# 63 gathers per image instead of 64, and the rows of the 64th column moved by SyncE

## The chip, the cores and the metric

The kernel runs on one core of a Trainium2 chip: TensorE (PE in the profile), VectorE (DVE), ScalarE (ACT), GpSimd (POOL) and SyncE (SP), each with an instruction queue of its own, held together by semaphores alone. The time is device microseconds of one execution; the kernel before has a median of 2766.53 us over three runs (2763.98 to 2769.66).

## The reference

A batch of 32 images passes through a patch tokenizer (49 tokens, to which 77 text tokens are joined, so 126 in all), an attention, a mixture of 32 experts, a second attention, and at last the layer that this change is about: a memory of 128 x 128 = 16384 rows, looked up by product keys. For each token 8 heads pick 8 rows each, 64 rows in all.

```python
def _L1_ffn_ref(queries, Wq, bq, keys, w_down_embed, w_up_embed):
    ...
    sub_scores = jnp.einsum('nhcf,hcef->nhce', qh, keys)
    s, idx = jax.lax.top_k(sub_scores, K)
    all_scores = (s[:, :, 0, :, None] + s[:, :, 1, None, :]).reshape(-1, H, K * K)
    all_idx = (idx[:, :, 0, :, None] * E + idx[:, :, 1, None, :]).reshape(-1, H, K * K)
    best_s, best_pos = jax.lax.top_k(all_scores, K)
    indices = jnp.take_along_axis(all_idx, best_pos, axis=-1)
    w_down = w_down_embed[indices]
    w_up = w_up_embed[indices]
    x = jnp.einsum('nd,nhkd->nhk', q_tok, w_down)
    x = jax.nn.gelu(x)
    vals = x * jax.nn.softmax(best_s, axis=-1)
    out = jnp.einsum('nhk,nhkd->nd', vals, w_up)
    return out.reshape(N, T, D)
...
h = h + _L1_ffn_ref(_layernorm(h, axis=-1), L1_ffn_Wq, L1_ffn_bq, L1_ffn_keys, ...)
```

## The kernel before

The images are worked on in 16 pairs. Tokens lie on the partitions (126 of 128), and a pair's two images beside each other in the free dimension. The work on a pair has three parts: `a` (tokenizer and first attention), `b` (experts, second attention, and the choice of the memory's rows) and `e` (the memory itself). A turn of the loop on TensorE, ScalarE and VectorE works on three pairs at once: `e` of one pair, `b` of the next, `a` of the one after, and the last pieces (`z`) of the pair before. The order of the pieces on each engine is written out by hand in SCHEDULE; a name such as `e_dots3b` is a piece of the part `e`. Pieces that begin with `x` work on the indices and weights of the second image of the pair that `e` has in hand.

The memory's rows are fetched by GpSimd. `w_down` and `w_up` are joined, so that a row has 256 numbers, 1 KB. One indirect DMA (L379), called a gather here, fetches one row for each of 128 partitions by a column of `idx`, an array of 128 x 2 x 64 indices; only 126 partitions have a token, and in the last two all indices are 0. So a pair takes 2 x 64 gathers. Sixteen make a quarter; a pair has eight quarters, k = 0 to 7, four for each image, and `ring` has four slots of one quarter. Before a quarter POOL waits until TensorE has used up the one that was in its slot (`up_mm`), and before the first quarter of an image also for its indices (`idx_ready`).

A quarter is used in this way. `e_dots` on VectorE (L1196) multiplies each of the 16 rows' first halves with the token's query and sums up, in two parts of eight rows, then forms the argument of the gelu; ScalarE takes the tanh; `e_values` forms the weights; ScalarE scales the second halves by them (L865); `e_up` on TensorE (L696) sums these. Of the eighth quarter all this is done at the start of the next turn (`z_dots7a`, `z_dots7b`, ...). `e_back` turns the sum round, and VectorE adds it to the stream (`y`), which SyncE stores (L402).

The indices come from `b_keys` (L1091, L1102), `b_best` and `b_rows` on VectorE, which leave them as floats in `idxf` (L1149); `indices` (L1178) turns them into integers. For the first image of the next pair this is at the end of a turn (`b_best0b`, `b_idx0`), for the second image in the middle of the next (`x_best1b`, `x_softmax`, `x_idx1`). SyncE's program is short: per turn the loads of a later pair's patches (L390) and text (L395) and two stores.

## Time and profile before

| | |
|---|---|
| median of the runs shown | 2766.53 us |
| the profiled execution's own time | 2763.25 us |
| its span | 2761.4 us |
| POOL busy | 1948.1 us, 71% |
| DVE busy | 1831.6 us, 66% |
| PE busy | 1773.7 us, 64% |
| ACT busy | 1139.0 us, 41% |
| gathers | 2048, 951 ns each |
| what the gathers move | 268.57 MB, 33.3% of 16 DMA engines |
| mean granted clock of TensorE | 0.74 |

The span is what the trace covers; the execution's own time is 1.85 us more. An engine's share is its busy time over the span, and none is above 71%, so shares alone don't tell the bound; the rows further down do. Times in rows are microseconds from the start of the span.

### The profile page before, as it was taken

Reading aid. Unit: us, or ns where it says so; the run is one execution under the profiler, and the core shown is the slowest. Engines: PE = TensorE matmul, PEld = TensorE weight load, DVE = VectorE, ACT = ScalarE, POOL = GpSimd, SP = SyncE. Lnnn points to the kernel's source line nnn. Section 1 sums busy time; section 2 is a strip of 40 time slices with the busy share of each in tenths; the row PEclk is TensorE's granted clock in tenths of the full one; section 3 lists DMA queues with packets and bytes.
Section 4 is the critical chain, followed back from the end, with each engine's and each line's share of the span. In section 5 each row is a group of like instructions: output and inputs, shape, how many; then the busy total and the mean of one; then the engine's idle time right before and its main releaser. Section 6 shows DMA issues by size and latency. Waiting matters only on the chain.

```text
span 2761.4 us, 44035 instructions
## 1 busy us (share of the span) xinstructions
PE 1773.7 (64%) x10656; PEld 1491.4 (54%) x10656; DVE 1831.6 (66%) x10580; ACT 1139.0 (41%) x3507; POOL 1948.1 (71%) x2052
## 2 busy tenths in 40 slices
PE   5967485765848677574858668485866848574312
PEld 3746364654746565464746557474655637464211
DVE  2567676767767666776766677676667768673621
ACT  1315334462533436353344635344453534444222
POOL 0037777777777777777777777777777777777775
PEclk9968687776868677686867767686877768775655
DMA  2013333333333333333333333333333333333332
GB/s 117 6 55 106 107 111 105 113 105 112 105 107 110 104 113 105 112 105 107 110 104 113 105 112 105 107 110 107 111 105 112 105 106 106 106 105 106 105 106 84
DMA packets 108610, 285.51 MB, mean 103 GB/s; under 512 B 33728, under 2 KB 40224, under 8 KB 108192
## 3 DMA queue, kind: packets, MB, share of 16 engines
q0 software_dynamic: 98304, 268.57, 33.3%
q1 hardware_dynamic: 10144, 15.45, 1.6%
q14 instruction: 141, 1.16, 0.1%
q8 instruction: 21, 0.34, 0.1%
HBM read 281.81 MB, written 2.06 MB: 103 GB/s over the span
## 4 chain that ended last, share of the span: by engine, by line
POOL 48%; issue 20%; DVE 19%; PE 9%; DMA 2%; ACT 1%; DVEq 0%; POOLq 0%; SPq 0%; ACTq 0%
POOL s_ring L379 48%; PE ps L427 7%; DVE s_i L1102 5%; DVE s_s L1091 4%; DVE s_ring L1196 3%; DMA s_ring<-rows,s_idx 2%; DVE s_bpos L1121 1%; DVE s_h L1061 1%; ACT s_prob L784 1%; DVE s_best L1116 1%; PE ps L696 1%; DVE s_picked L1147 1%; PE ps L559 1%; DVE s_sums L1110 0%; PE ps L432 0%
## 5 line engine op out<-in xcount | busy, mean ns | idle before, releaser
L379 POOL DMA_INDIRECT s_ring<-rows,s_idx x2048 | 1947.9, 951 | 796.5 <-issue 790.4
L696 PE MATMUL ps<-s_w_tok,s_ring 126*128 126x126 f32 x2048 | 394.8, 363 | 390.6 <-ACT s_ring L865 390.4
L865 ACT ACTIVATE s_ring<-s_ring,s_val 126x128 f32<-126x128 f32 x2048 | 616.5, 396 | 51.5 <-DVE s_val L1219 51.5
L1196 DVE CUSTOM_DVE_ANT_0 s_ring<-s_ring,ps 126x128 f32<-126x128 f32 x2048 | 440.5, 282 | 278.4 <-DMA s_ring<-rows,s_idx 270.8
L696 PEld LDWEIGHTS ps<-s_w_tok,s_ring 126*128 126x128 f32 x2048 | 338.6, 194 | 431.7 <-ACT s_ring L865 421.9
L1061 DVE SCALAR_TENSOR_TENSOR s_h<-ps,s_wmoe,s_h 126x128 f32<-126x128 f32 x1024 | 287.8, 343 | 105.1 <-PE ps L427 77.3
L819 ACT ACTIVATE s_hidT<-ps 128x504 f32<-128x504 f32 x256 | 151.4, 591 | 447.9 <-PE ps L427 447.9
L427 PE MATMUL ps<-s_hnTB,s_w_moe 128*128 128x252 f32 x1024 | 299.8, 420 | 0.0
L427 PEld LDWEIGHTS ps<-s_w_moe,s_hidT 128*126 128x126 f32 x2048 | 270.4, 195 | 40.9 <-issue 24.8
L427 PE MATMUL ps<-s_w_moe,s_hidT 128*126 128x128 f32 x2048 | 279.4, 281 | 11.6 <-DVEq L1067 10.5
L427 PE MATMUL ps<-s_w_pk,s_qhT 64*126 64x128 f32 x1024 | 98.0, 354 | 182.8 <-DVE s_i L1102 182.0
L427 PEld LDWEIGHTS ps<-s_hnTB,s_w_moe 128*128 128x128 f32 x1024 | 195.0, 212 | 27.7 <-issue 10.7
L427 PEld LDWEIGHTS ps<-s_w_pk,s_qhT 64*126 64x126 f32 x1024 | 86.0, 255 | 192.7 <-DVE s_i L1102 190.6
L856 ACT ACTIVATE s_gt<-s_gu 126x16 f32<-126x16 f32 x128 | 29.4, 230 | 387.5 <-DVE s_gu L1208 387.5
L427 PEld LDWEIGHTS ps<-s_vA,s_probT 126*126 126x126 f32 x1024 | 176.7, 274 | 1.9
L850 ACT ACTIVATE s_ez<-s_ez 126x64 f32<-126x64 f32 x32 | 8.2, 256 | 409.8 <-DVE s_ez L1159 409.8
L427 PE MATMUL ps<-s_vA,s_probT 126*126 126x17 f32 x1024 | 176.2, 325 | 0.0
L784 ACT ACTIVATE s_prob<-ps,s_nmx 126x126 f32<-126x126 f32 x512 | 135.1, 414 | 82.3 <-DVE s_nmx L999 82.3
L1196 DVE DVE_READ_ACCUMULATOR2_ANT s_xd<- 126x1 f32 x2048 | 168.4, 82 | 0.0
L559 PE MATMUL ps<-s_w_tok,s_prob 126*126 126x126 f32 x512 | 104.2, 351 | 95.4 <-ACT s_prob L784 95.4
L559 PEld LDWEIGHTS ps<-s_w_tok,s_prob 126*126 126x126 f32 x512 | 75.5, 179 | 125.6 <-ACT s_prob L784 121.8
L1102 DVE FIND_INDEX8 s_i<-s_s,ps 126x8 uint32<-126x128 f32 x512 | 136.6, 290 | 0.0
(137 smaller groups left out, 2246.9 us busy)
## 6 DMA issues: line engine op xcount, KB each, us to landing
s_ring<-rows,s_idx POOLq DMA_INDIRECT x2048
s_patches<-patches SPq DMA_DIRECT2D x16, 294.0 KB, 3.1
s_w_moe<-pack_moe SPq DMA_DIRECT2D x1, 4128.0 KB, 15.8
out<-s_y SPq DMA_DIRECT2D x32, 63.0 KB
s_h<-txt SPq DMA_DIRECT2D x16, 77.0 KB
s_w_pk<-pack_pk SPq DMA_DIRECT2D x1, 1032.0 KB, 18.4
s_w_at<-pack_at SPq DMA_DIRECT2D x1, 777.5 KB, 6.3
s_w_tok<-pack_tok SPq DMA_DIRECT2D x1, 742.0 KB, 4.2
```

Of the source, the lines that this page charges most:

```text
L379: pool.indirect_dma_start(ring[:, k % SLOTS, r, :], None, rows, bass.IndirectOffsetOnAxis(ap=idx[:, k // HQ, col:col + 1], axis=0),).then_ ...
L427: return pe.matmul(out_, lhsT, rhs, start=start, stop=stop)
L559: last = pe.transpose(ps[0:S, b, h * S:(h + 1) * S], prob[:, b * HB + h, :], ident[0:S, 0:S])
L696: last = pe.matmul(ps[0:D, 7, j * S:(j + 1) * S], ring[0:S, k % SLOTS, r, D:2 * D], ident[0:S, 0:S], start=k % HQ == 0 and r == 0, stop=k ...
L784: last = act.activation(prob[:, g, :], ps[0:S, g // HB, (g % HB) * S:(g % HB + 1) * S], ACT.Exp, bias=nmx[n][:, g:g + 1])
L819: act.activation(hidT[:, n % 2, :, :, :].rearrange("p e j s -> p (e j s)"), bank(HID_BANKS[n % 2], 128, EG * 2 * S), ACT.Relu).then_inc(hi ...
L856: act.activation(gt[:, k % 2, :], gu[:, k % 2, :], ACT.Tanh).then_inc(gt_sb.sem, 1)
L865: last = act.activation(row, row, ACT.Copy, scale=val[:, k % 2, r:r + 1])
L1061: dve.scalar_tensor_tensor(h1[:, j, :], ps[0:S, m % 2, col:col + D], wmoe[:, j, e:e + 1], h1[:, j, :], ALU.mult, ALU.add).then_inc(c.sem, 1)
L1091: dve.max(s8[:, j, h, half, :], scores).then_inc(c.sem, 1)
L1102: last = dve.max_index(i8[:, j, h, half, :], s8[:, j, h, half, :], scores)
L1196: dve.tensor_tensor_reduce(out=row, in0=row, in1=qcur[:, k // HQ, :], scale=1.0, scalar=0.0, op0=ALU.mult, op1=ALU.add, accum_out=xd[:, b, ...
```

## The change

Per image 63 columns are gathered instead of 64. The two partitions without a token, 126 and 127, get the indices of the 64th column: partition 126 those of tokens 0 to 62, partition 127 those of tokens 63 to 125, one per gather. So the 63 gathers fetch all of the 64th column's rows, but in the wrong partitions, one row beside the other. After each quarter SyncE moves them by two DMAs to `moved_rows`, where each lies in its token's partition. They are read as the 16th row of an image's last quarter, which has 15 gathers.

To bring an index to another partition, VectorE multiplies the 64th column with a table that has a one where a token's place in its half is (`nth`), and TensorE adds two products: the 63 columns times the identity, and that product times a table of the two partitions (`lane`). `indices` reads the sum in PSUM.

SyncE's program is written anew: `serve` has the same loads and stores as before, with the moves between them. POOL waits before each quarter also for the moves out of the slot's former quarter (`moved`), and VectorE before the second part of an image's last quarter for the moves of all four. The transposed outputs of a pair's two images now share one place in PSUM.

```diff
+LANES, HALFTOK = 128, S // 2
+GCOLS = KPT - 1
+def gathers_of(k):
+    return QK - 1 if k % (QUARTERS // 2) == QUARTERS // 2 - 1 else QK
...
-        b_q a_pTa b_k a_pTb a_pva a_pvb b_v b_scoresa b_scoresb e_up1a e_up1b e_up2a b_pTa b_pTb b_pva
+        b_q a_pTa x_spread1 b_k a_pTb a_pva a_pvb b_v b_scoresa b_scoresb e_up1a e_up1b e_up2a b_pTa b_pTb b_pva
...
+            "lane": (S, LANES), "nth": (S, GCOLS)},
...
-        idx = sb("idx", [128, 2, KPT], U32)
+        idx = sb("idx", [LANES, 2, GCOLS], U32)
+        moved_rows = sb("moved_rows", [S, 2, 2 * D])
+        idx_ps = ps[0:LANES, 6, 3 * D:3 * D + 2 * GCOLS].rearrange("p (j c) -> p j c", j=2)
+        def row_of(k, r):
+            if r < gathers_of(k):
+                return ring[0:S, k % SLOTS, r, :]
+            return moved_rows[:, k // (QUARTERS // 2), :]
...
+                    pool.wait_ge(moved[k % SLOTS].sem, moved[k % SLOTS].at(pair, 2 * 16 * (k // SLOTS)))
+                    pool.sem_inc(passed_pool, 1)
-                    for r in range(QK):
+                    for r in range(gathers_of(k)):
...
+            def move(pair, k):
+                j, n, at = k // HQ, gathers_of(k), (k % HQ) * QK
+                if k % HQ == 0:
+                    sp.wait_ge(up_mm.sem, up_mm.at(pair - 1, (j + 1) * HQ))
+                    sp.sem_inc(passed_sp, 1)
+                sp.wait_ge(gathered[k % SLOTS].sem, gathered[k % SLOTS].at(pair, 16 * n * (k // SLOTS + 1)))
+                for half in range(2):
+                    sp.dma_start(moved_rows[half * HALFTOK + at:half * HALFTOK + at + n, j, :],
+                                 ring[S + half:S + half + 1, k % SLOTS, 0:n, :]
+                                 ).then_inc(moved[k % SLOTS].sem, 16)
...
+            def serve(pair, ahead=None, first=False):
+                if ahead is not None:
+                    load_patches(ahead)
+                move(pair, 0)
+                if not first:
+                    store(pair - 1, 1)
+                for k in range(1, HQ + 1):
+                    move(pair, k)
+                store(pair, 0)
+                move(pair, HQ + 1)
+                if ahead is not None:
+                    load_txt(ahead)
+                move(pair, HQ + 2)
+                move(pair, HQ + 3)
...
+            def spread(j):
+                def lanes(pair):
+                    pe.wait_ge(idxf_sb.sem, idxf_sb.at(pair, j + 1))
+                    mm(idx_ps[:, j, :], ident[0:S, :], idxf[:, j, 0:GCOLS], True, False)
+                    mm(idx_ps[:, j, :], W("pk", "lane"), tail[:, j, :], False, True).then_inc(idx_mm.sem, 1)
+                return lanes
...
+                    dve.tensor_scalar(tail[:, j, :], W("pk", "nth"), idxf[:, j, GCOLS:KPT], None, ALU.mult
+                                      ).then_inc(idxf_sb.sem, 1)
...
-                dve.tensor_copy(idx[0:S, j, :], idxf[:, j, :]).then_inc(idx_ready[j].sem, 1)
+                dve.wait_ge(idx_mm.sem, idx_mm.at(pair, j + 1))
+                dve.tensor_copy(idx[:, j, :], idx_ps[:, j, :]).then_inc(idx_ready[j].sem, 1)
...
+                    if part == 1 and gathers_of(k) < QK:
+                        for n in range(SLOTS):
+                            dve.sem_inc(passed_dve, 1)
+                            dve.wait_ge(moved[n].sem, moved[n].at(pair, 2 * 16 * (k // SLOTS + 1)))
```

SyncE's program, one turn of its loop before: `s_h` is where the text goes, `out` the result; the semaphores are those of the pieces named above.

```order
L390 ISA [waits xT_mm]
L390 DMA s_patches<-patches 128x588
L395 ISA [waits h1_sb]
L395 DMA s_h<-txt 77x2x128
L401 ISA
L402 ISA [waits y_sb]
L402 DMA out<-s_y 126x128
L401 REGISTER_ALU
L402 ISA [waits y_sb]
L402 DMA out<-s_y 126x128
```

The second half of the same turn now, from the fifth quarter on; for every quarter stand a wait for its gathers and two moves.

```order
L433 REGISTER_ALU [waits up_mm]
L435 DMA s_moved_rows<-s_ring 16x1x256 [waits gathered0]
L435 DMA s_moved_rows<-s_ring 16x1x256
L440 ISA
L441 ISA [waits y_sb]
L441 DMA out<-s_y 126x128
L435 DMA s_moved_rows<-s_ring 16x1x256 [waits gathered1]
L435 DMA s_moved_rows<-s_ring 16x1x256
L422 ISA [waits h1_sb]
L422 DMA s_h<-txt 77x2x128
L435 DMA s_moved_rows<-s_ring 16x1x256 [waits gathered2]
L435 DMA s_moved_rows<-s_ring 16x1x256
```

The store of the first image stands between the moves of the fifth and the sixth quarter, and the text load between those of the sixth and the seventh.

VectorE's program where the second image's indices are made (`x_best1b`, `x_softmax`, `x_idx1`), before:

```order
L1149 SCALAR_TENSOR_TENSOR s_idxf<-s_picked 126x64 [waits steps_x]
L1152 REGISTER_ALU
L1159 TENSOR_TENSOR s_ez<-s_best 126x64 [waits steps_x]
L1165 TENSOR_REDUCE s_esum<-s_ez 126x8 [waits val_sb,ez_sb]
L1166 REGISTER_ALU
L1167 RECIPROCAL s_esum<-s_esum 126x8 [waits steps_x]
L1168 REGISTER_ALU
L1169 TENSOR_TENSOR s_wcur<-s_ez,s_esum 126x64 [waits steps_x]
L1171 REGISTER_ALU
L1178 CAST s_idx<-s_idxf 126x64 [waits gathered3,steps_x]
```

And now, with the multiplication by `nth` and the wait for TensorE:

```order
L1217 SCALAR_TENSOR_TENSOR s_idxf<-s_picked 126x64 [waits steps_x]
L1220 REGISTER_ALU
L1224 TENSOR_SCALAR s_tail<-s_w_pk,s_idxf 126x63 [waits steps_x]
L1230 TENSOR_TENSOR s_ez<-s_best 126x64
L1236 TENSOR_REDUCE s_esum<-s_ez 126x8 [waits val_sb,ez_sb]
L1237 REGISTER_ALU
L1238 RECIPROCAL s_esum<-s_esum 126x8 [waits steps_x]
L1239 REGISTER_ALU
L1240 TENSOR_TENSOR s_wcur<-s_ez,s_esum 126x64 [waits steps_x]
L1242 REGISTER_ALU
L1250 CAST s_idx<-ps 128x63 [waits idx_mm,gathered3,steps_x]
```

The softmax steps now follow the added operation, and the conversion reads PSUM behind TensorE's semaphore.

TensorE's program at the same place now; the two rows of 128x63 are the added ones (`x_spread1`), ahead of them stand the transposes `a_pTa`, behind them `b_k`.

```order
L619 MATMUL ps<-s_w_tok,s_prob 126x126 [waits exp_sb0]
L619 MATMUL ps<-s_w_tok,s_prob 126x126 x3
L750 REGISTER_ALU
L487 MATMUL ps<-s_idxf,s_w_tok 128x63 [waits idxf_sb]
L487 MATMUL ps<-s_tail,s_w_pk 128x63
L701 ISA
L487 MATMUL ps<-s_hnTB,s_w_at 128x252 [waits qk_sb1]
L487 MATMUL ps<-s_hnTB,s_w_at 128x252
```

All that stands behind the two rows now waits for VectorE's indices too.

## Rows read from the trace of the kernel before

**Rows 1.** Groups of instructions, POOL: busy us, mean ns, idle us before, by releaser

```profile
L379 POOL DMA_INDIRECT s_ring<-rows,s_idx x2048 | 1947.9, 951 | 796.5 <-issue 790.4 <-DVE s_idx L1178 4.6 <-PE ps L696 1.5
```

**Rows 2.** Timeline, POOL: start us, us, instruction, idle before and its releaser

```profile
173.36 1.08 POOL L379 DMA_INDIRECT s_ring<-rows,s_idx  x1 [172.91 <-issue]
...
1457.54 0.95 POOL L379 DMA_INDIRECT s_ring<-rows,s_idx  x1 [0.30 <-issue]
1458.79 0.95 POOL L379 DMA_INDIRECT s_ring<-rows,s_idx  x1 [0.30 <-issue]
...
2743.89 0.95 POOL L379 DMA_INDIRECT s_ring<-rows,s_idx  x1 [0.30 <-issue]
```

**Rows 3.** Timeline, DVE: looks at gathered quarters

```profile
938.07 0.29 DVE L1196 CUSTOM_DVE_ANT_0 s_ring<-s_ring,ps 126x128 f32<-126x128 f32 x1 [0.50 <-DMA s_ring<-rows,s_idx]
...
1419.90 0.29 DVE L1196 CUSTOM_DVE_ANT_0 s_ring<-s_ring,ps 126x128 f32<-126x128 f32 x1 [2.50 <-DMA s_ring<-rows,s_idx]
...
1460.21 0.29 DVE L1196 CUSTOM_DVE_ANT_0 s_ring<-s_ring,ps 126x128 f32<-126x128 f32 x1 [5.86 <-DMA s_ring<-rows,s_idx]
...
1461.88 0.28 DVE L1196 CUSTOM_DVE_ANT_0 s_ring<-s_ring,ps 126x128 f32<-126x128 f32 x1
```

**Rows 4.** Timeline, DVE and POOL: second image's conversion and first gather, three pairs

```profile
409.12 0.20 DVE L1178 CAST s_idx<-s_idxf 126x64 uint32<-126x64 f32 x1
...
414.26 0.95 POOL L379 DMA_INDIRECT s_ring<-rows,s_idx  x1 [0.30 <-issue]
...
733.24 0.20 DVE L1178 CAST s_idx<-s_idxf 126x64 uint32<-126x64 f32 x1
...
735.88 0.95 POOL L379 DMA_INDIRECT s_ring<-rows,s_idx  x1 [0.30 <-issue]
...
1535.86 0.20 DVE L1178 CAST s_idx<-s_idxf 126x64 uint32<-126x64 f32 x1
...
1539.13 0.95 POOL L379 DMA_INDIRECT s_ring<-rows,s_idx  x1 [0.30 <-issue]
```

**Rows 5.** Timeline, PE and DVE, 1531 to 1545 us

```profile
1531.47 0.76 PE L559 MATMUL ps<-s_w_tok,s_prob 126*126 126x126 f32 x4 [0.38 <-ACT s_prob L784]
1534.00 2.05 PE L427 MATMUL ps<-s_hnTB,s_w_at 128*128 128x252 f32 x4 [1.78 <-ACT s_qT L749]
...
1534.19 0.22 DVE L1149 SCALAR_TENSOR_TENSOR s_idxf<-s_picked 126x64 f32<-126x64 f32 x1
1534.56 0.23 DVE L1159 TENSOR_TENSOR s_ez<-s_best 126x64 f32<-126x64 f32 x1
1535.11 0.22 DVE L1165 TENSOR_REDUCE s_esum<-s_ez 126x8 f32<-126x64 f32 x1 [0.32 <-ACT s_ez L850]
...
1544.41 0.26 DVE L1006 RECIPROCAL s_rden<-ps 126x16 f32<-126x16 f32 x1 [2.06 <-PE ps L427]
```

**Rows 6.** Timeline, PE and DVE, 1433 to 1448 us

```profile
1433.81 1.22 PE L427 MATMUL ps<-s_w_at,s_oT 128*126 128x128 f32 x4
1434.82 2.61 PE L696 MATMUL ps<-s_w_tok,s_ring 126*128 126x126 f32 x16
...
1439.47 0.22 DVE L1149 SCALAR_TENSOR_TENSOR s_idxf<-s_picked 126x64 f32<-126x64 f32 x1
...
1447.61 0.40 DVE L1016 TENSOR_TENSOR s_h<-s_h,ps 126x256 f32<-126x256 f32 x1
```

**Rows 7.** SyncE: last store's issue, wait for its landing; L390's loads to landing

```profile
2759.41 0.32 SPq L402 DMA_DIRECT2D out<-s_y  x1
...
SPq L421 <- DMA out<-s_y: 1.3, 1, 1.3
...
DMA to landing us min/median/max: 2.8/3.1/9.3
```

**Rows 8.** Timeline, DVE, before the first gather

```profile
171.80 0.23 DVE L1149 SCALAR_TENSOR_TENSOR s_idxf<-s_picked 126x64 f32<-126x64 f32 x1
172.06 0.20 DVE L1178 CAST s_idx<-s_idxf 126x64 uint32<-126x64 f32 x1
```

More of the change, by code:

```diff
@@ L331, in fusion_program @@
         idx_ready = [signal(f"idx_ready{n}", 1) for n in range(2)]
-        gathered = [signal(f"gathered{n}", 2 * 16 * QK) for n in range(SLOTS)]
+        idxf_sb = signal("idxf_sb", 2)
+        idx_mm = signal("idx_mm", 2)
+        gathered = [signal(f"gathered{n}", 2 * 16 * gathers_of(n)) for n in range(SLOTS)]
+        moved = [signal(f"moved{n}", 2 * 2 * 16, credit=2 * 2 * 16) for n in range(SLOTS)]
         gu_sb = signal("gu_sb", QUARTERS)
@@ L386, in _, with load_patches @@
         def _(sp):
-            def load(pair):
+            def load_patches(pair):
                 sp.wait_ge(xT_mm.sem, xT_mm.at(pair, 0))
@@ L392, in load, with load_txt @@
                              ).then_inc(patches_in.sem, 16)
+            def load_txt(pair):
                 sp.wait_ge(h1_sb.sem, h1_sb.at(pair, 0))
@@ L412, in _ @@
             sp.dma_start(packed["pk"][:, :], packs["pk"]).then_inc(loaded["pk"].sem, 16)
-            load(1)
-            load(2)
-            with sp.Fori(3, PAIRS) as pair:
-                load(pair)
-                store(pair - 3)
+            for pair in (1, 2):
+                load_patches(pair)
+                load_txt(pair)
+            serve(0, 3, first=True)
+            with sp.Fori(4, PAIRS) as ahead:
+                serve(ahead - 3, ahead)
             for pair in range(PAIRS - 3, PAIRS):
-                store(pair)
+                serve(pair)
+            store(PAIRS - 1, 1)
             for j in range(2):
@@ L863, in scaled @@
                     for r in range(part * HK, (part + 1) * HK):
[L864 removed]
+                        row = row_of(k, r)[:, D:2 * D]
                         last = act.activation(row, row, ACT.Copy, scale=val[:, k % 2, r:r + 1])
@@ L1192, in dots @@
                     b = k % 2
-                    dve.wait_ge(gathered[k % SLOTS].sem, gathered[k % SLOTS].at(pair, 16 * QK * (k // SLOTS + 1)))
+                    dve.wait_ge(gathered[k % SLOTS].sem,
+                                gathered[k % SLOTS].at(pair, 16 * gathers_of(k) * (k // SLOTS + 1)))
+                    if part == 1 and gathers_of(k) < QK:
+                        for n in range(SLOTS):
+                            dve.sem_inc(passed_dve, 1)
+                            dve.wait_ge(moved[n].sem, moved[n].at(pair, 2 * 16 * (k // SLOTS + 1)))
                     for r in range(part * HK, (part + 1) * HK):
-                        row = ring[0:S, k % SLOTS, r, 0:D]
+                        row = row_of(k, r)[:, 0:D]
                         dve.tensor_tensor_reduce(out=row, in0=row, in1=qcur[:, k // HQ, :], scale=1.0, scalar=0.0,
```

45 lines of the change are left out of this document (24 added, 21 removed).

## The prediction

> **What bounds the kernel now.** First the groups of instructions on POOL. One group does everything: 2048 gathers, 0.95 us busy each, with 796.5 us of idle time ahead of them, nearly all put down to "issue" and almost none to another engine [rows 1]. Of that idle time 172.9 us is one piece, the start-up. Then POOL's timeline: the first gather starts at 173.36, the last at 2743.89, so 2047 steps take 2570.5 us, 1.256 us each [rows 2]. Between two neighbours it is 1.25 us, also where one pair of images ends and the next begins [rows 2]: the waits that stand there cost nothing, as POOL's sequencer passes them while the gather ahead is still busy. So from 173 us to the end the time is a count of gathers, and VectorE, ScalarE and TensorE follow. In VectorE's timeline each first look at a gathered quarter that had to wait shows how far ahead VectorE was: 0.5 to 2.5 us at the sixth quarter of a pair and 5.9 us at the eighth, pair after pair [rows 3].
>
> One feedback is close. The indices of a pair's second image are made in the turn that begins when the last quarter of the pair before has landed, and POOL needs them 64 gathers into that turn. The conversion to integers (L1178) ends 4.94, 2.44 or 3.07 us before POOL's first gather of that image in three of the pairs [rows 4]. Over all 16: 4.9 in five, 4.3 in three, 3.1 in two, 2.4 in four, above 20 in the last two. How much of it is needed shows at the start, where POOL really stood waiting: the conversion ends at 172.26, the gather starts at 173.36 [rows 2, 8]. So 1.1 us of lead is used up by the hand-over, and the true spare time is 1.3 to 3.8 us.
>
> **The change part by part.** The sum is made against the profiled execution, 2763.25 us with a span of 2761.4; the median of the runs shown, 2766.53, is 3.28 us above it.
>
> Gathers: one fewer per image, 32 in all, at 1.25 us of POOL's time [rows 2]: **-40.0 us**. Each still fetches 128 rows. POOL's added wait per quarter stands in the same place as the one on up_mm, which costs nothing [rows 2]; I take 0, and as the upper bound the 0.30 us of issue that each gather shows, 128 times, 38 us.
>
> Start: between the indices as floats and their conversion now stand one more VectorE operation (0.2 us, as L1178) and two TensorE products into 128 x 63, with nothing beside them. An operation of that size starts 0.26 us before the next here [rows 8], and four products into 126 x 128 took 1.22 us [rows 6]. That is 0.26 + 2 x 0.30 + two hand-overs of 0.2: **+1.3 us**, between 0.9 and 1.6.
>
> The move. VectorE reads column 64 only in the second half of a pair's fourth and eighth quarter, and there waits for the moves of all four quarters of that image; those of the first three landed 20 us and more before. At the fourth quarter VectorE comes long after the landing: until the last two pairs its timeline has no wait for a gather there. At the eighth it stands waiting for the gather and starts at once, 1460.21; the second half began at 1461.88, 1.67 us later [rows 3]. SyncE sees the gather at the same moment and issues two transfers of 15 rows. Issuing one takes 0.32 us, and a 63 KB store is complete 1.3 us after that [rows 7]. So the second move lands 0.32 + 0.32 + 1.3 = 1.95 us after the gather at least. The upper bound is the loads of 294 KB, 3.1 us to landing, 3.45 with the issue ahead [rows 7]. So VectorE waits w = 0.3 to 1.8 us; not below zero, as nothing is taken from its queue. A move is nearer in size to the store, plus VectorE's own wake-up, 0.3 us at such waits [rows 5]: I take **w = 0.8**.
>
> Both moves read one partition each, 126 and 127. The Trainium skill (SBUF — State Buffer, "Door 1: The DMA port swizzle") gives a transfer about 27 GB/s for each SBUF port that its partitions reach, and puts both of these on one port; by that figure 2 x 15 KB take an estimated 1.1 us there, w would be near 1.4 and the sum below -29 us, 2737. No row here shows a transfer out of a single partition.
>
> Behind this wait stand the rest of that quarter and the next layers of two later pairs, all the way to the second image's indices. The feedback loop is so lengthened by w and by 0.25 us (the added VectorE operation; TensorE's two products lie beside the softmax steps from 1534.56 to 1535.86 [rows 4, 5]). It is shortened by the one gather that the second image loses, 1.25 us, while POOL's own turn is shortened by two, 2.5. A pair therefore loses max(0, w + 0.25 + 1.25 + 1.1 - slack) = max(0, 3.4 - slack): 0.96 us in the four pairs at 2.44, 0.34 in the two at about 3.07, nothing in the others: **+4.5 us**. With w = 0.3 it is 1.8, with w = 1.8 it is 10.7; if only 0.3 us of lead were needed, 0.
>
> Order on TensorE: the second image's products stand after the first transposes, ending at 1532.2, and before the product that began at 1534.00 [rows 5]. They wait for the indices at 1534.4 + 0.25 and hold the queue up to about 1535.3, so what follows, up to VectorE's L1006 that waits for it 2.06 us [rows 5], comes 1.3 us later. The cover is VectorE's wait at the later quarters [rows 3]. The first image's products wait until 1439.9 for the indices [rows 6]; queued behind them are the sums of the fifth quarter, which ran at 1434.82 [rows 6] and are needed by POOL at 1458.79 [rows 2]: hidden by some 16 us. In SyncE's queue the moves of the seventh quarter now stand behind the text load, which waits for L1016 until 1448.0 [rows 6]; they are read only after 1460.
>
> End: the last eighth quarter has the same wait with nothing behind it, w: **+0.8 us**.
>
> Sum: -40.0 + 1.3 + 4.5 + 0.8 = -33.4. That is 2729.9 us for the profiled execution, and on the scale of the median **2733 us**. With the bounds of w and of the start: 2729.5 to 2740.5.
>
> **The rivals.**
> A: the hand-over needs no such lead or the moves land at the lower bound, and POOL never waits: -40.0 + 1.2 + 0.4 = -38.4, **2728**. For it: the conversion ends ahead of POOL in every pair [rows 4]. Against it: the 1.1 us at the start [rows 2, 8].
> B: VectorE's turn becomes the bound. Tightest waits 0.5 + 5.9 = 6.4 us [rows 3]. Gone from them: 2.5 (fewer gathers), 0.8 (w), 0.5 (two operations), 1.3 (TensorE's queue), 0.3 (a hand-over at the fourth quarter). 1.0 is left. Were the added costs twice as large, 1.9 would be missing in pairs like that one; with 1 us lost in each of 14 pairs it is -40.0 + 14 + 2 = -24, **2743**. Against it: other pairs have 2 us more [rows 3].
> C, the slower side: the moves land late. With slacks summing to 53.6 us over the 14 pairs, the loss is 14 w + 14 x 2.6 - 53.6, and with start and end the total is 15 w - 55.9. It turns positive at w = 3.7, when the moves land 5.4 us after the gather. With 6.5 us, w = 4.8: +16, **2783**. For it: one load took 9.3 us [rows 7]; against it: the median is 3.1 for 294 KB.
> D: the wait added to each quarter costs POOL what the gather saves: -40.0 + 38 + 2 = 0, **2766**. Against it: the pitch of 1.25 us across such waits [rows 2].
>
> **How the numbers follow.** The forecast gets 0.53, A 0.25, B 0.12, C 0.06, D 0.04. What counts as no change is within 0.2%, 5.5 us. Forecast, A and B are faster: 0.90; D is the same: 0.04; C slower: 0.06. The range runs from A less a microsecond of scatter, 2727, past B to 2752; C and D stay outside. The likeliest case alone holds 2729 to 2741.
>
> **What would show it.** POOL: 2016 gathers, first start near 174.7, pitch still 1.25. At the first gather of the second image, gaps of up to 1 us put down to L1250, the conversion's new line, in some pairs: none in A, 3 us and more in C, and 0.3 us at every quarter's start in D. VectorE: a wait of 0.3 to 1.8 us, for the moves, within the eighth quarter and none in the fourth; the wait of 5.9 us smaller, and gone in B. SyncE: 256 moves, two per quarter, complete about 2 to 3 us after the gather. Wrong would be a pitch other than 1.25, or a bound on another engine.

## The result, and the profile after

The changed kernel takes **2756.72 us** (median of 5 runs, 2753.23 to 2757.27) against 2766.53 us for the kernel before in the same comparison: ratio 0.996, 95% interval 0.9949 to 0.9971. That is faster by 0.4%, about 10 us. The forecast was 2733 with a range of 2727 to 2752, so the time lies outside the range and the gain is less than a third of what was promised (33.5 us).

The profiled execution took 2753.23 us, 10.02 us less than the one before. The group of gathers in the kernel after, and the chain of work that ended last (shares of the span by engine), after and then before:

```profile
L404 POOL DMA_INDIRECT s_ring<-rows,s_idx x2016 | 1917.7, 951 | 815.2 <-issue 809.7
...
DVE 28%; POOL 27%; PE 21%; issue 18%; DMA 4%; ACT 1%; DVEq 1%; SPq 0%; POOLq 0%; ACTq 0%
```

```profile
POOL 48%; issue 20%; DVE 19%; PE 9%; DMA 2%; ACT 1%; DVEq 0%; POOLq 0%; SPq 0%; ACTq 0%
```

There are 2016 gathers of the same 951 ns as in [rows 1], but POOL's idle time ahead of them has grown by 18.7 us, and POOL holds 27% of the chain where it held 48%: VectorE and TensorE together now hold half of it. POOL's timeline (start us, us, instruction, idle before and its releaser) shows where it stands still. These are its first gather, the first gather of the ninth pair (called pair 8, counting from 0), the step from that pair's first image to its second, and the last gather:

```profile
174.55 1.08 POOL L404 DMA_INDIRECT s_ring<-rows,s_idx  x1 [174.09 <-issue]
...
1454.80 0.95 POOL L404 DMA_INDIRECT s_ring<-rows,s_idx  x1 [0.31 <-issue]
...
1531.42 0.95 POOL L404 DMA_INDIRECT s_ring<-rows,s_idx  x1 [0.30 <-issue]
1532.67 0.95 POOL L404 DMA_INDIRECT s_ring<-rows,s_idx  x1 [0.30 <-issue]
1536.01 0.94 POOL L404 DMA_INDIRECT s_ring<-rows,s_idx  x1 [2.39 <-issue]
1537.26 0.94 POOL L404 DMA_INDIRECT s_ring<-rows,s_idx  x1 [0.30 <-issue]
...
2732.36 0.95 POOL L404 DMA_INDIRECT s_ring<-rows,s_idx  x1 [0.30 <-issue]
```

The pitch is still 1.25 us, at the start of quarters too, apart from single steps 0.1 to 0.5 us longer that both kernels have (11.9 us in all after, 11.8 before). One place is new: from 1532.67 to 1536.01, ahead of the second image's first gather, the step is 3.34. That gap of 2.09 us over the pitch stands in the middle of 11 pairs, 1.48 in pair 1 and 2.72 in pair 10, and no pair before has one. The 16 steps together lose 27.21 us. With that the result adds up:

| | us |
|---|---|
| first gather starts later (174.55 for 173.36) | +1.19 |
| 32 gathers fewer at 1.25 | -40.0 |
| gaps at the second image's first gather | +27.21 |
| other small differences of the pitch | +0.07 |
| last gather to the end (20.87 for 19.36) | +1.51 |
| sum, and measured | -10.02 |

So the gathers went as promised, and 27 of the 40 us were lost again as a wait for the second image's indices, the feedback loop for which the prediction had charged 4.5.

**What makes the loop longer.** VectorE's two looks at the eighth quarter (the halves of z_dots7) in the kernel after, which answer to 1460.21 and 1461.88 in [rows 3], and then SyncE's issues of the two moves of a quarter (x2 is both moves, us is both together), first for a quarter of 16 rows, then for that eighth quarter, which has 15:

```profile
1456.62 0.29 DVE L1274 CUSTOM_DVE_ANT_0 s_ring<-s_ring,ps 126x128 f32<-126x128 f32 x1 [4.96 <-DMA s_ring<-rows,s_idx]
...
1460.27 0.29 DVE L1274 CUSTOM_DVE_ANT_0 s_ring<-s_ring,ps 126x128 f32<-126x128 f32 x1 [1.90 <-DMA s_moved_rows<-s_ring]
```

```profile
1417.16 1.16 SPq L435 DMA_DIRECT2D s_moved_rows<-s_ring  x2
...
1456.61 1.70 SPq L435 DMA_DIRECT2D s_moved_rows<-s_ring  x2
```

The second half starts 3.65 us after the first instead of 1.67, of which 1.90 is the wait for the moves (it is 1.46 to 2.0 us in the pairs looked at; 29.4 us in 17 waits in all). SyncE needs 1.70 us to issue the two moves of 15 rows, and VectorE starts 1.96 us after the second issue ended.

The rest is seen by following the same six VectorE instructions in a pair of before in which POOL had most time in hand (pair 13, first gather at 2262.35) and in pair 8 of after (first gather at 1454.80): the end of the eighth quarter's GELU argument (s_gu), the router (s_el), the first expert sum (s_h), the choice of the second image's rows (s_sums, then s_idxf), the conversion (s_idx). First before, then after:

```profile
2262.35 0.94 POOL L379 DMA_INDIRECT s_ring<-rows,s_idx  x1 [0.31 <-issue]
...
2267.80 0.18 DVE L1208 TENSOR_TENSOR s_gu<-s_gb,s_xd 126x16 f32<-126x16 f32 x1
...
2275.72 0.20 DVE L1027 TENSOR_SCALAR s_el<-s_el 126x64 f32<-126x64 f32 x1 [2.06 <-ACT s_el L811]
...
2284.18 0.35 DVE L1061 SCALAR_TENSOR_TENSOR s_h<-ps,s_wmoe,s_h 126x128 f32<-126x128 f32 x1 [0.88 <-PE ps L427]
...
2325.86 0.67 DVE L1110 TENSOR_TENSOR s_sums<-s_s 126x512 f32<-126x512 f32 x1
...
2335.85 0.23 DVE L1149 SCALAR_TENSOR_TENSOR s_idxf<-s_picked 126x64 f32<-126x64 f32 x1
...
2337.53 0.20 DVE L1178 CAST s_idx<-s_idxf 126x64 uint32<-126x64 f32 x1
```

```profile
1462.54 0.18 DVE L1286 TENSOR_TENSOR s_gu<-s_gb,s_xd 126x16 f32<-126x16 f32 x1
...
1470.59 0.20 DVE L1095 TENSOR_SCALAR s_el<-s_el 126x64 f32<-126x64 f32 x1 [1.80 <-ACT s_el L879]
...
1479.97 0.35 DVE L1129 SCALAR_TENSOR_TENSOR s_h<-ps,s_wmoe,s_h 126x128 f32<-126x128 f32 x1 [1.81 <-PE ps L487]
...
1522.76 0.69 DVE L1178 TENSOR_TENSOR s_sums<-s_s 126x512 f32<-126x512 f32 x1
...
1532.72 0.22 DVE L1217 SCALAR_TENSOR_TENSOR s_idxf<-s_picked 126x64 f32<-126x64 f32 x1
...
1534.66 0.23 DVE L1250 CAST s_idx<-ps 128x63 uint32<-128x63 f32 x1
```

| stretch | before, pair 13 | after, pair 8 | longer by |
|---|---|---|---|
| pair's first gather to s_gu | 5.45 | 7.74 | 2.29 |
| to the router | 7.92 | 8.05 | 0.13 |
| to the first expert sum | 8.46 | 9.38 | 0.92 |
| to the choice of rows | 41.68 | 42.79 | 1.11 |
| to the indices as floats | 9.99 | 9.96 | -0.03 |
| to the conversion | 1.68 | 1.94 | 0.26 |
| sum | 75.18 | 79.86 | 4.68 |

The first stretch and the added VectorE step make 2.5 of the 4.68 us: the wait for the moves delays the second half by 1.98, the last quarter was ready 0.26 later behind the pair's first gather than in pair 13 of before, and the step costs 0.26. Two more are lost in the first layers' expert steps, which the change does not touch. There the stretch from 8 to 52 us behind the pair's first gather shows what differs. The columns are: window, its length, busy us of PE, PEld, DVE, ACT and POOL with counts, the granted clock of TensorE (1.00 is 2.4 GHz, 0.50 is 1.2 GHz), DMA share, GB/s. First pair 13 of before, then pair 8 of after:

```profile
2270.35:2278.35 8.00, 6.61 (x27) 4.89 (x28) 4.05 (x22) 4.43 (x15) 6.12 (x7) 0.50 0.37 110
2278.35:2282.35 4.00, 4.00 (x16) 2.86 (x16) 2.57 (x15) 0.00 (x0) 2.84 (x3) 0.50 0.35 102
2282.35:2286.35 4.00, 3.96 (x26) 3.43 (x25) 2.37 (x9) 1.35 (x3) 3.08 (x4) 0.94 0.34 98
2286.35:2306.35 20.00, 15.19 (x99) 12.75 (x99) 16.09 (x80) 4.44 (x9) 15.12 (x17) 1.00 0.37 109
2306.35:2314.35 8.00, 8.00 (x52) 7.03 (x52) 6.77 (x35) 3.39 (x7) 6.17 (x7) 1.00 0.38 108
```

```profile
1462.80:1470.80 8.00, 4.19 (x21) 3.62 (x22) 4.09 (x22) 5.63 (x20) 6.11 (x7) 0.50 0.47 146
1470.80:1474.80 4.00, 4.00 (x12) 1.81 (x11) 2.58 (x13) 0.63 (x2) 2.84 (x4) 0.50 0.33 98
1474.80:1478.80 4.00, 4.00 (x16) 3.64 (x16) 2.69 (x14) 0.31 (x1) 3.09 (x4) 0.50 0.36 107
1478.80:1498.80 20.00, 16.80 (x108) 14.18 (x106) 14.60 (x74) 5.39 (x11) 15.13 (x17) 0.98 0.38 110
1498.80:1506.80 8.00, 6.32 (x34) 5.80 (x35) 5.85 (x29) 2.07 (x4) 6.18 (x7) 0.79 0.38 110
```

In the stretch from 20 to 24 us (third row) the clock is 0.94 before and 0.50 after, and in the stretch from 44 to 52 (fifth row) 1.00 before and 0.79 after. TensorE had stood idle for 3.81 of the 8 us of the first row in after, for 1.39 in before. The pattern holds pair by pair: in after all of pairs 2 to 13 have 0.50 and 0.79; in before pairs 3 to 8 have 0.61 to 0.77 and 0.81 to 0.89 and convert 77.1 to 77.8 us behind their first gather, and the other seven of pairs 1 to 13 have 1.00 in the second of these stretches and convert at 75.2 to 75.6. That is the same split as the leads of 2.4 to 3.1 and of 4.3 to 4.9 us which the prediction lists for all pairs and [rows 4] shows for three. What remained to be found out was which part each of the two has: the wait itself, and the clock.

### The profile page after: what moved, and what is told of

Its sections match the earlier page's. It is cut to its first block, busy times and chain, and to the rows that moved or that the text cites. A ratio compares the mean times of both kernels' runs of the same rounds, so it can differ in the third digit from the quotient of the medians.

```text
span 2751.4 us, 44984 instructions
## 1 busy us (share of the span) xinstructions
PE 1812.8 (66%) x10784; PEld 1524.2 (55%) x10784; DVE 1847.8 (67%) x10611; ACT 1138.3 (41%) x3507; POOL 1917.9 (70%) x2020
## 3 DMA queue, kind: packets, MB, share of 16 engines
q14 instruction: 143, 1.17, 0.1%
## 4 chain that ended last, share of the span: by engine, by line
DVE 28%; POOL 27%; PE 21%; issue 18%; DMA 4%; ACT 1%; DVEq 1%; SPq 0%; POOLq 0%; ACTq 0%
POOL s_ring L404 27%; PE ps L487 17%; DVE s_i L1170 4%; DVE s_s L1159 3%; DVE s_ring L1274 3%; DMA s_ring<-rows,s_idx 3%; DVE s_h L1129 3%; PE ps L763 2%; DVE s_bpos L1189 2%; DMA s_moved_rows<-s_ring 1%; DVE s_best L1184 1%; PE ps L492 1%; DVE s_stats L987 1%; DVE s_picked L1215 1%; DVE s_nmx L1067 1%
## 5 line engine op out<-in xcount | busy, mean ns | idle before, releaser
L404 POOL DMA_INDIRECT s_ring<-rows,s_idx x2016 | 1917.7, 951 | 815.2 <-issue 809.7
L933 ACT ACTIVATE s_ring<-s_ring,s_val 126x128 f32<-126x128 f32 x2016 | 607.3, 397 | 51.4 <-DVE s_val L1297 49.3
L763 PE MATMUL ps<-s_w_tok,s_ring 126*128 126x126 f32 x2016 | 412.6, 380 | 268.6 <-ACT s_ring L933 267.0
L763 PEld LDWEIGHTS ps<-s_w_tok,s_ring 126*128 126x128 f32 x2016 | 355.7, 204 | 310.8 <-ACT s_ring L933 301.4
L487 PE MATMUL ps<-s_hnTB,s_w_moe 128*128 128x252 f32 x1024 | 307.2, 428 | 0.0
L487 PEld LDWEIGHTS ps<-s_w_moe,s_hidT 128*126 128x126 f32 x2048 | 275.7, 198 | 39.7 <-issue 21.7
L487 PE MATMUL ps<-s_w_moe,s_hidT 128*126 128x128 f32 x2048 | 281.9, 283 | 10.7 <-DVEq L1135 9.4
L487 PEld LDWEIGHTS ps<-s_hnTB,s_w_moe 128*128 128x128 f32 x1024 | 198.8, 216 | 28.5 <-issue 10.7
L487 PE MATMUL ps<-s_w_pk,s_qhT 64*126 64x128 f32 x1024 | 98.5, 355 | 158.6 <-DVE s_i L1170 157.9
L487 PEld LDWEIGHTS ps<-s_vA,s_probT 126*126 126x126 f32 x1024 | 154.9, 244 | 1.9
L487 PE MATMUL ps<-s_vA,s_probT 126*126 126x17 f32 x1024 | 155.9, 303 | 0.0
```

Source lines behind the costliest of these rows:

```text
L404: pool.indirect_dma_start(ring[:, k % SLOTS, r, :], None, rows, bass.IndirectOffsetOnAxis(ap=idx[:, k // HQ, col:col + 1], axis=0),).then_ ...
L487: return pe.matmul(out_, lhsT, rhs, start=start, stop=stop)
L763: last = pe.matmul(ps[0:D, 7, j * S:(j + 1) * S], row_of(k, r)[:, D:2 * D], ident[0:S, 0:S], start=k % HQ == 0 and r == 0, stop=k % HQ == ...
L933: last = act.activation(row, row, ACT.Copy, scale=val[:, k % 2, r:r + 1])
```

## The experiments

All kernels are made from the kernel after, except e13. "Gap" is POOL's step into a second image, less 1.25 us, and "gaps" their sum over 16 pairs. The theory of the first four runs: VectorE's wait for the moves of the eighth quarter lies on the loop, at its own length. Its rivals there were the detour of the indices over TensorE, and POOL itself, held by its added wait or by the moves' traffic. After these four a new rival was formed, which the later expectations call the second theory (it is not the Theory 2 of the first four, the detour): the wait pushes the expert steps to where TensorE's granted clock is low, and that multiplies its price.

**e1_wait_late.** VectorE waits ahead of the one moved row, not ahead of the eight rows of the second half.

```diff
-                    if part == 1 and gathers_of(k) < QK:
-                        for n in range(SLOTS): ... dve.wait_ge(moved[n].sem, ...)
                     for r in range(part * HK, (part + 1) * HK):
+                        if r >= gathers_of(k):
+                            for n in range(SLOTS): ... dve.wait_ge(moved[n].sem, ...)
                         row = row_of(k, r)[:, 0:D]
```

> The changed kernel, with VectorE's wait for the moves placed just ahead of the one moved row instead of ahead of all eight rows of the second half. Theory 1 (the last quarter's moves lie on the loop: landing of a pair's last quarter, VectorE, indices of the second image, GpSimd): seven rows at 0.21 us now hide 1.46 us of the wait, it falls from 1.9 to about 0.5 us, the gap of 2.1 us at each second image falls to about 0.6, and about 12 pairs give -17 us: near 2739 us for a median of 2756.7. Theory 2 (the detour of the indices over TensorE makes the loop long): the gap stays, 2757. Theory 3 (GpSimd is held by its own added wait or by contention with the moves): the gap stays, 2757.

Measured: 2730.25 us, ratio 0.988 (0.9863 to 0.9896), better than the 2739 expected. The wait in pair 8, as VectorE's timeline shows it:

```profile
1453.57 0.29 DVE L1273 CUSTOM_DVE_ANT_0 s_moved_rows<-s_moved_rows,ps 126x128 f32<-126x128 f32 x1 [0.16 <-DMA s_moved_rows<-s_ring]
```

Seven products of the second half now lie beside the moves. Over pairs 1 to 13 the waits at the eighth quarter sum to 1.9 us instead of 23.4, and the gaps fall from 27.2 to 5.5: 21.5 us less wait, 21.7 us less gap. So the wait is what the loss hangs on, and the sum alone would fit a wait at its own length. Where the rest stands does not fit it: all of it is in pairs 3, 7, 9, 11 and 13, with waits of 0 to 0.4 us like the others'. These five have a clock of 0.79 to 0.81 from 44 to 52 us, and the other eight of pairs 1 to 13 have 1.00.

**e2_no_last_move.** No move for an image's last quarter, and nobody waits for it.

```diff
                 j, n, at = k // HQ, gathers_of(k), (k % HQ) * QK
+                if n < QK:
+                    return
```

> The changed kernel without the moves of each image's last quarter: the rows of 30 tokens in the 64th column are left out (zeros of the start stand there), and nobody waits for that quarter's moves; the six other quarters are moved and waited for. Theory 1: no wait in the eighth quarter, the loop is 2 us shorter, gaps of 0 to 0.3 us are left: 2728 to 2733 us. Theory 2: 2757, the detour is still there. Theory 3: GpSimd's wait at the first quarter of the second image and 192 of 256 moves are still there, 2750 to 2757.

Measured: 2729.14 us, ratio 0.9881 (0.9864 to 0.9897), gaps 2.0 us. With w = 0 the prediction's own sum is -40.0 + 1.3 + 0.6 = -38.1, 2728. So the other three quarters of the moves and the detour of the indices over TensorE, which both stay, cost next to nothing: the detour falls as a rival. The traffic of the last quarter's own moves went together with the wait here; e9 below, which has the delay without these moves and loses nearly as much as after, rules it out.

**e3_idx_early.** The move stays and the wait stays; the second image's choice of rows comes earlier in VectorE's order, its products earlier in TensorE's.

```diff
-  m12 m13 m14 m15 m16 a_k b_norm2 x_best1a a_scoresb x_best1b x_softmax x_idx1 e_dots1a e_dots1b
+  m12 m13 x_best1a x_best1b m14 m15 x_idx1 m16 a_k b_norm2 a_scoresb e_dots1a e_dots1b x_softmax
```

> The changed kernel with the second image's choice of rows (x_best1a, x_best1b) and its indices some 10 us earlier in VectorE's order, behind m13, with TensorE's two products behind m15. The moves and all waits for them stay. Theory 1: the loop is about 10 us shorter, GpSimd never waits at the second image although VectorE still waits 1.9 us in the eighth quarter: 2729 us or a little more. Theory 2: the same, as the detour is off the loop too. Theory 3: the gap stays, 2757.

Measured: 2741.48 us, ratio 0.9927 (0.9911 to 0.9944). The indices now come 9 to 10 us ahead, and still POOL stands at the sixth quarter in some pairs and at the second image in others, for another reason. POOL's first gather of the second image in pair 9, then TensorE's timeline:

```profile
1688.79 0.94 POOL L404 DMA_INDIRECT s_ring<-rows,s_idx  x1 [1.11 <-PE ps L763]
```

```profile
1686.80 1.02 PE L763 MATMUL ps<-s_w_tok,s_ring 126*128 126x126 f32 x8
```

L763 is the last reader of the part of the ring that POOL is about to refill. What VectorE does earlier for the second image, it does later for the first. One loop was shortened, and a second one close behind it kept 12 us of the 27 that e2 gives back.

**e4_64th_kept.** The 64th gather is put back, unread; all that the change added stays.

```diff
-                    for r in range(gathers_of(k)):
+                    for r in range(QK):
```

> The changed kernel with a 64th gather put back: it fetches the 63rd column once more into a place that nobody reads; moves, detour and waits are as in the changed kernel. It shows what the added parts cost without the saving. Theories 1 and 2: the loop is one gather longer, 160.4 + 1.25 = 161.6 us for each of 12 pairs and 2.5 us more in the four others, +25: 2782 us, slower than the kernel before by 15. If the added parts cost nothing and something else had kept the gain away: 2767 to 2769, the kernel before plus the longer start and end.

Measured: 2769.99 us, ratio 1.003 (1.002 to 1.0039). The 2782 of the wait at its own length was wrong: only pairs 1 and 7 lose 0.83 us each, although VectorE waits 1.5 us for the moves there too. These two pairs have the clock at 0.50 and 0.79 and convert at 79.8 us; the other eleven have 0.58 to 0.78 and 1.00, and convert at 76.9 to 77.9. So with the same wait the same loop was 2 to 3 us shorter, and its clock was higher. From this came the second theory. It also shows that a wait of 1.5 us does not by itself bring the low clock: here POOL's turn is longer by the gathers put back.

**e8_pause_3 and e9_pause_6.** As e2, with VectorE held for a known time in the place of the wait, by three or six products whose results nobody reads.

```diff
+                    if part == 1 and gathers_of(k) < QK:
+                        for r in range(3):          # 6 in e9
+                            dve.tensor_tensor_reduce(out=pad[:, 1 + r, :], in0=pad[:, 0, :], in1=qcur[:, k // HQ, :], ...)
```

> As e2_no_last_move (no moves for each image's last quarter, so that the 64th column's rows of 30 tokens per image are left out), with three products of 126x128 of 0.29 us each that VectorE works off ahead of the second half of each image's last quarter: a wait of 0.87 us of known length in the place of the wait for the moves, close to the 0.8 us of the prediction. By the prediction's own sum with the slacks of the kernel before (pairs with 2.44 and 3.06 us lose 0.4 to 1.0 us): 2732 to 2734. If the slacks of the kernel before did not carry over and every pair now runs with the longer loop (second theory, TensorE's clock in the MoE steps): 12 pairs lose 1 to 1.4 us more than in e2_no_last_move, 2741 to 2746. If the loss in the kernel after came from the moves' traffic and not from VectorE's wait: 2729.

> As e8_pause_3 with six products: 1.74 us in the place of the wait (the kernel after waited 1.46 to 2.0 us), the 64th column's rows of 30 tokens per image left out again. By the prediction's sum with the slacks of the kernel before, w = 1.74 gives 2738 to 2740. If the longer loop holds in every pair: 2752 to 2757, near the kernel after. If the moves' traffic made the loss: 2729.

Measured: 2732.63 us, ratio 0.9883 (0.9866 to 0.9899), and 2757.15 us, ratio 0.9969 (0.9956 to 0.9981). The expectations took a product at the 0.29 us of its row; in a row of them each starts 0.21 us after the one ahead, so the pauses were 0.62 and 1.25 us. The prediction's formula, a pair's loss = max(0, w + 2.6 - lead), summed for each w over the 16 leads that the prediction lists, beside the gaps of the traces:

| kernel | w | formula | gaps measured | median |
|---|---|---|---|---|
| e2 | 0 | 0.6 | 2.0 | 2729.14 |
| e8 | 0.62 | 3.4 | 8.0 | 2732.63 |
| e9 | 1.25 | 7.2 | 24.1 | 2757.15 |
| after | 1.9 | 11.6 | 27.2 | 2756.72 |

The gaps are those of the profiled execution; for e8 that took 2739.84 us, 7 more than the median, so its other executions probably lost less. Between the medians the first 0.62 us cost 3.5 and the next 0.63 cost 24.5 (by the ratios 0.6 and 23.8; by the gaps 6.0 and 16.1), and beyond that little is added. The price of the wait is not in proportion to it, but close to a step. In e8 both sides of it stand in one trace, pair 9 and then pair 11, each from 20 to 24 us and from 44 to 52 behind its first gather (columns as in the windows above):

```profile
1627.29:1631.29 4.00, 4.00 (x17) 3.67 (x16) 1.90 (x10) 0.59 (x1) 3.09 (x4) 0.50 0.38 107
...
1651.29:1659.29 8.00, 6.58 (x36) 6.06 (x37) 5.93 (x30) 2.30 (x5) 6.17 (x7) 0.79 0.38 106
```

```profile
1948.00:1952.00 4.00, 4.00 (x25) 3.70 (x24) 2.75 (x12) 1.15 (x3) 3.03 (x4) 0.86 0.37 107
...
1972.00:1980.00 8.00, 8.00 (x53) 7.05 (x52) 6.76 (x36) 3.47 (x7) 6.17 (x7) 1.00 0.37 105
```

Pair 9 converts at 79.77 us and has a gap of 2.08; pair 11, with the same pause, converts at 76.29 and has none. In e8 four of pairs 1 to 13 have the clock at 0.50 from 20 to 24 us, in e9 twelve; the seven of e9 with 0.79 or less from 44 to 52 us lose 2.1 to 4.0 us each, the six with 1.00 there 0.2 to 1.5.

**e7_sixteen_rows.** The last two moves take 16 rows, row 15 of the third quarter with them; the third quarter's take 15.

```diff
+                lo = k % SLOTS * QK - (1 if k % HQ == HQ - 1 else 0)
+                hi = k % SLOTS * QK + (QK if k % HQ < HQ - 2 else QK - 1)
-                                 ring[S + half:S + half + 1, k % SLOTS, 0:n, :]
+                                 rows_in[S + half:S + half + 1, lo:hi, :]
```

> The last quarter's two moves take 16 rows instead of 15 (row 15 of the third quarter goes with them, and the third quarter's moves take 15). In the kernel after, SyncE spent 0.57 us on the issue of a 16-row move and 0.83 to 0.85 us on that of a 15-row one. If the count of rows sets the issue (first theory), the two last issues take 1.14 us together instead of 1.70, VectorE's wait ahead of the eighth quarter falls from 1.9 to about 1.3 us, and the pair gives back 0.56 us in 12 or 13 pairs: about 2749. If the last quarter's moves are slow for where they stand (rival: the state of the queue, the gathers beside them), both issues still take 1.7 us together, the third quarter's stay at 1.14 us, and the time is 2755 to 2759.

Measured: 2752.26 us, ratio 0.9957 (0.9941 to 0.9974), which cannot be told from after. SyncE's issue and VectorE's wait in pair 8:

```profile
1454.71 1.17 SPq L442 DMA_DIRECT2D s_moved_rows<-s_ring  x2
```

```profile
1457.93 0.29 DVE L1281 CUSTOM_DVE_ANT_0 s_ring<-s_ring,ps 126x128 f32<-126x128 f32 x1 [1.46 <-DMA s_moved_rows<-s_ring]
```

The issue did what was expected, 1.17 us for 1.70, and the third quarter's moves, now of 15 rows, take 0.83 us each, so the count of rows sets it. The waits fell to 1.0 to 1.5 us. The 7 us did not follow: gaps are 23.2 us, and all pairs from 1 to 13 but one have the clock at 0.50 or 0.51 and 0.79. This is still the upper side of the step.

**e10_fill, e11_fill_late, e12_after_again.** e10 leaves the wait as it is and gives TensorE ten matmuls behind a_x, where it had nothing to do; e11 has these and the late wait of e1; e12 is the kernel after once more, beside them.

```diff
-        a_x b_hnT1 a_cs z_up7a
+        a_x z_fill b_hnT1 a_cs z_up7a
+            def z_fill(pair):
+                for n in range(10):
+                    mm(ps[:, 3, 0:252], ident, W("moe", "keys")[:, 0:252], True, True)
```

> The kernel after, with ten matmuls of 128x252 put on TensorE behind a_x, into a bank that nothing reads at that time; TensorE stood idle there for 5.6 us (1460.99 to 1466.61 in the kernel after), so they take nobody's place. The wait for the moves is kept as it is. Second theory (a wait beyond about 1 us pushes the MoE steps to where TensorE's granted clock is low, 0.50 in the stretch 20 to 24 us and 0.79 in the stretch 44 to 52 us behind a pair's first gather, and that costs the loop another 2 us): with TensorE busy ahead of these steps the granted clock is at 1.00 earlier, the conversion of the second image's indices starts about 2 us sooner (77 to 78 us behind the pair's first gather instead of 79.8), and the time is 2728 to 2738. If the wait's own length is all that counts, or if the filler does not change the granted clock: conversion at 79.8 us and 2754 to 2759. If the filler delays the tail of the eighth quarter: slower than 2759.

> The same filler, and VectorE waits for the moves only ahead of the one moved row (as in e1_wait_late, 2730 us, where six of 13 pairs still lost 0.8 to 1.5 us at a granted clock of 0.79 to 0.81). Second theory: no pair is left at the low clock, no gap at a second image's first gather, 2722 to 2728. If the filler does nothing to the clock: 2726 to 2735, as e1_wait_late.

> The kernel after as it is, beside the other two on the same chip: 2753 to 2759, gaps of 2.1 us at the second image's first gather in 12 of 14 pairs, granted clock 0.79 in the stretch 44 to 52 us behind a pair's first gather.

Measured: e10 **2728.74 us**, ratio 0.9881 (0.9865 to 0.9898); e11 **2725.45 us**, ratio 0.9863 (0.9846 to 0.9879); e12 2755.61 us, ratio 0.9972 (0.9963 to 0.9982), gaps 24.5 us, with 0.79 from 44 to 52 us in 11 of pairs 1 to 13 and 1.00 in the other two, which lose 0.2 and 0. TensorE's idle time at the filler's place in pair 8 of after:

```profile
1466.61 0.68 PE L492 MATMUL ps<-s_w_tok,s_hnB 126*128 126x126 f32 x2 [5.62 <-DVE s_hnB L1007]
```

In e10, pair 8 (first gather at 1442.50), VectorE's wait, the filler (ten matmuls, recorded as twenty), TensorE's first two expert products (recorded as four), and the windows from 8 to 24 and from 44 to 52 us:

```profile
1447.94 0.29 DVE L1278 CUSTOM_DVE_ANT_0 s_ring<-s_ring,ps 126x128 f32<-126x128 f32 x1 [1.77 <-DMA s_moved_rows<-s_ring]
```

```profile
1448.24 4.44 PE L487 MATMUL ps<-s_w_moe,s_w_tok 128*128 128x252 f32 x20
...
1456.85 1.12 PE L487 MATMUL ps<-s_hnTB,s_w_moe 128*128 128x252 f32 x4
```

```profile
1450.50:1458.50 8.00, 6.30 (x39) 4.53 (x37) 5.16 (x27) 6.03 (x21) 6.14 (x7) 1.00 0.41 123
1458.50:1462.50 4.00, 4.00 (x29) 3.40 (x28) 3.47 (x20) 0.69 (x2) 2.84 (x3) 1.00 0.36 98
1462.50:1466.50 4.00, 3.96 (x28) 3.31 (x26) 3.06 (x12) 1.78 (x4) 3.06 (x4) 1.00 0.37 106
...
1486.50:1494.50 8.00, 8.00 (x53) 7.16 (x52) 6.99 (x36) 3.02 (x6) 6.17 (x7) 1.00 0.39 106
```

The wait of 1.77 us is still there, and the loss is not: gaps are 2.6 us, in three of the four of pairs 1 to 13 in which the clock was still 0.50 from 16 to 20 us. The other nine have 1.00 there; in after no pair has. In pair 8 the clock stands at 1.00 from 8 us on, the same two expert products took 1.12 us where they took 2.05 in after, and the conversion comes at 74.35 us instead of 79.86. A kernel that does ten useless matmuls per pair is 1% faster than the one without them. The Trainium skill (TensorE: Matmul & The Clock Gate, "Part 1: The HAM clock gate (the "warmup" mystery)") says that the low clock is the state at rest and that activity releases it. The trace agrees: in pair 8 of e10 TensorE was busy without a pause from 1444.21 on, and the granted clock was 0.50 from 1444.50 to 1446.50, 0.62 from 1446.50 to 1448.50 and 1.00 from there, while in after it stayed at 0.50 over the 5.62 us of idle time. So in this pair the clock rose as the filler began; what the filler did was to keep TensorE at work behind it. With both edits, in e11, no pair has a gap.

**e6_late_start.** The late wait of e1, and the second image's choice of rows at the very start of the turn.

```diff
-  b_norm1 a_x a_cs b_router a_enh m1 m2 m3 z_sum1 e_take a_h0 m4 e_dots0a
+  b_norm1 a_x a_cs x_best1a b_router a_enh x_best1b m1 m2 m3 a_h0 m4 x_idx1 z_sum1 e_take e_dots0a
```

> VectorE waits for the moves only ahead of the one moved row (as in e1_wait_late), and the second image's choice of rows is made at the start of the turn (VectorE: x_best1a behind a_cs, x_best1b behind b_router, x_idx1 and then z_sum1 and e_take behind m4; TensorE: x_spread1 behind m4), so its indices are written some 50 us before they are needed. If the wait in the index loop was all that kept the gain back (first theory), no gap above 1.25 us is left at a second image's first gather, every pair takes 158.2 to 158.5 us and the time is 2724 to 2729. Rival: the 6 us that VectorE spends earlier in the turn are taken from the quarters of the pair's first image, and POOL waits for up_mm at the fifth or sixth quarter as in e3_idx_early: 2735 to 2742.

Measured: 2734.08 us, ratio 0.9887 (0.9871 to 0.9904). The indices come 41 us ahead and no second image waits, as expected; the time was missed by 5 us. Pairs 1 to 13 take 157.9 to 159.0 us where they take 158.1 to 158.6 in e11. POOL's and VectorE's timelines in pair 8:

```profile
1459.84 1.42 POOL L404 DMA_INDIRECT s_ring<-rows,s_idx  x1 [0.30 <-issue]
```

```profile
1460.57 1.11 DVE L1184 MAX8 s_best<-s_sums 126x8 f32<-126x64 f32 x8
```

The gather that runs beside this, and beside the sums of 126x512 just ahead of it, takes 1.42 us instead of 0.95; in 8 to 10 of the 16 pairs each half of the choice makes one gather start 0.4 us or more late. Added up, POOL's longer steps away from the second images' first gathers make 17.7 us here and 11.8 in e11, which is 5.9 of the 6.6 us between the two profiled executions; the end makes 1.0, and the start nothing (first gather at 177.42, in e11 at 177.76).

**e13_before_fill.** The kernel before, with the filler of e10.

> The kernel before with the same ten matmuls behind a_x. There no pair waits for its indices: POOL issues a gather every 1.25 us throughout and the indices are in time by 2.4 to 4.9 us. If the filler helps the kernel after only by shortening its index loop (second theory), the time here stays that of before, 2759 to 2767. If the filler speeds the kernel by something else, some 20 us or more would show here as well.

Measured: 2766.82 us, ratio 1.0004 (0.9994 to 1.0014). Where POOL never waits for its indices, the filler gives nothing. Its 27 us in e10 come through the loop. The leads of before moved with the clock, though: in the eleven of pairs 1 to 13 with 0.99 or 1.00 from 44 to 52 us they are now 6.2 to 9.4 us, and in pairs 3 and 9, with 0.87 to 0.88 there, 3.7 and 3.1. So the spare time from which the prediction took its losses follows the clock.

## Why the prediction was wrong, by its own steps

- **Gathers, -40.0.** Right: 2016 of them, pitch 1.25.
- **Start, +1.3.** The total, 1.19, came out by luck. From the indices as floats to the first gather 1.56 us passed before (171.80 to 173.36 [rows 2, 8]), and 3.22 pass now:

```profile
171.33 0.23 DVE L1217 SCALAR_TENSOR_TENSOR s_idxf<-s_picked 126x64 f32<-126x64 f32 x1
...
173.05 0.22 DVE L1250 CAST s_idx<-ps 128x63 uint32<-128x63 f32 x1 [1.21 <-PE ps L487]
```

So the steps cost 1.66, just above the upper bound of 1.6, and in the profiled execution the floats happened to be there 0.47 us earlier. The first gather of e12, the same kernel, starts at 173.00, 1.55 us before that of after.

- **POOL's added wait, 0 (rival D, 0.30 a quarter).** Right: the pitch at a quarter's start is 1.25.
- **The hand-over, 1.1 us of lead used up.** Right: in the pairs that wait, 1.12 us pass from the end of the conversion (1534.66 + 0.23) to the gather (1536.01). The place was right as well, and so were the 0.25 us of the added step (0.26).
- **w = 0.8, bounds 0.3 to 1.8.** This term failed: 1.90 us in pair 8. Both parts were borrowed from rows of another shape [rows 7]. An issue was taken at the 0.32 us of a store; a move of 15 rows out of one partition took 0.85, and there are two. A landing was taken at 1.3 us, 1.6 with VectorE's wake-up; 1.96 passed. By the figure that the prediction cites from the Trainium skill for one port (SBUF — State Buffer, "Door 1: The DMA port swizzle"), which it left out of its sum, its estimate of the wait was 1.4; that is nearer, but the two issues alone took 1.06 us more than was put down for them, and no run separates a port's share in the landing.
- **The price of w, a pair's max(0, 3.4 - slack), together 4.5.** This failed too, and it is the larger part. With the right w the formula gives 11.6 us; 27.2 were lost. It took the 16 leads of before as fixed properties of the pairs. They went with TensorE's clock, as e13 shows, and with the wait in the loop the clock was at the lower level in all of pairs 1 to 13 of after (in 11 of them in e12). e8, with 0.62 us, close to the 0.8 taken, has 2732.63, and the forecast was 2733; but the agreement is in part luck, as its trace loses 8.0 us where the formula gives 3.4, in five pairs with a clock of 0.79 or 0.80 and in no other. e10 shows the cause: with the full wait and the clock at 1.00 in most pairs, 2728.74.
- **End, +0.8.** 1.51, again w.
- **Order on TensorE and SyncE, hidden.** VectorE still waits 4.96 us for the gather at the eighth quarter, so rival B did not come about.
- **The range.** Its upper end was set by rival B, not by the loop: w at its upper bound was priced at 10.7 us. Between pauses of 0.62 and 1.25 us lay 24 us by the medians, 16 by the gaps.

The wait's share and the clock's share don't add: removing the wait leaves 2.0 to 5.5 of the 27.2 us, raising the clock leaves 2.6. What is not settled is why the granted clock sinks again from 44 to 52 us behind a pair's first gather: in pair 8 of after TensorE stood idle for 2.69 us as it fell, but in pair 13 of before it stood idle for 2.88 at the same piece of work, and the clock stayed at 1.00. Nor is it settled why e4 kept the higher level with a wait of 1.5 us, or why VectorE's wait is 1.46 us in some pairs and 2.0 in others.

## What to carry to other kernels

When the spare time of a loop differs from turn to turn, find out why before subtracting from it: here the levels came from TensorE's clock, and 0.63 us more of a pause took the pairs with the low clock from four to twelve of 13. Put a wait for a late transfer ahead of the single element that needs it (25 us here, e1 against e12), and look at what an idle TensorE does to the clock of the chain that follows it. Price a DMA by a row of the same shape, issue and landing apart; without one, keep the range open at that end.
